# Scans and multiplications by C over pairs of states, a front with one PSUM bank, and constant biases, in a fused Mamba and mixture-of-experts layer

## The diff under test

- The decays of two states that follow one another go into the two banks of one PSUM tensor `[P, 2, L]`. There are two such tensors, four banks in all, where there were three single banks.
- VectorE scans both states in one instruction over 1024 elements. So that the second state starts from nothing, ScalarE writes a zero over the first decay of the second bank by a one-element copy, and its exponential covers the other 511.
- The multiplication by C covers both states as well. The states' ring `hc` holds three pairs, where it held six single ones.
- The bank that this takes comes from the front: `fp` is now one bank, so the transposes, input projections, dt projections and z projections of a sequence wait for each other's readers. The slots in which the steps stand are other ones.
- In the feed-forward net ScalarE's second copy (x + bias) is gone; VectorE adds that bias in its maximum (`leaky`).
- Biases that were columns of zeros, ones or an epsilon in SBUF are constants.

```diff
-NHC = 6
-NSS = 3
+NHC = 3
+NSS = 2
...
-        ss = [ctx.enter_context(nc.psum_tensor(f"ss{i}", [P, L], F32)) for i in range(NSS)]
+        ss = [ctx.enter_context(nc.psum_tensor(f"ss{i}", [P, 2, L], F32)) for i in range(NSS)]
...
-        fp = [ctx.enter_context(nc.psum_tensor(f"fp{i}", [P, L], F32)) for i in range(2)]
+        fp = ctx.enter_context(nc.psum_tensor("fp", [P, L], F32))
...
             def copy_f1(j):
...
                     nc.scalar.activation(f1[:, j, :], bp[j % 2][:, :], ACT.Identity, scale=SLOPE,
-                                         bias=f1_slope_b[:, j:j + 1])
-                    nc.scalar.activation(bp[j % 2][:, :], bp[j % 2][:, :], ACT.Identity,
-                                         bias=f1_b[:, j:j + 1]).then_inc(f1_copied, 1)
+                                         bias=f1_slope_b[:, j:j + 1]).then_inc(f1_copied, 1)
...
             def decay(s, k):
 
-                j, st = divmod(k, DS)
+                q, (j, st) = k // 2, divmod(k, DS)
+                both = ss[q % NSS]
                 if st == 0:
                     act.wait_ge(dt_ready, JT * s + j + 1)
-
-                held = used_before(k, NSS, UNITS)
-                if held % UNITS in POOL_UNITS:
-                    wait(act, scan_done, UNITS * s + held + 1)
-                else:
-                    wait(act, hc_ready, len(VECTOR_UNITS) * s + vector_done(held))
-                nc.scalar.activation(ss[k % NSS][:, :], dt[:, j, :], ACT.Exp, scale=a_neg[:, j, st:st + 1],
-                                     bias=zero_bias[:, 0:1]).then_inc(exp_done, 1)
+                if k % 2 == 0:
+
+                    held = used_before(q, NSS, PAIRS)
+                    if held % PAIRS in POOL_PAIRS:
+                        wait(act, scan_done, PAIRS * s + held + 1)
+                    else:
+                        wait(act, hc_ready, len(VECTOR_PAIRS) * s + vector_done(held))
+                    nc.scalar.activation(both[:, 0, :], dt[:, j, :], ACT.Exp, scale=a_neg[:, j, st:st + 1], bias=0.0)
+                    return
+
+                nc.scalar.activation(both[:, 1, 0:1], zero_bias[:, 0:1], ACT.Copy)
+                nc.scalar.activation(both[:, 1, 1:L], dt[:, j, 1:L], ACT.Exp, scale=a_neg[:, j, st:st + 1],
+                                     bias=0.0).then_inc(exp_done, 1)
...
             def x_in(j):
                 def step(s):
                     pe.wait_ge(h_ready, FT * (s + 1))
-                    if j >= 2:
-                        pe.wait_ge(conv_done, JT * s + j - 1)
-                    in_proj(fp[j % 2][:, :], j * P).then_inc(xin_full, 1)
+                    if j >= 1:
+                        pe.wait_ge(conv_done, JT * s + j)
+                    in_proj(fp[:, :], j * P).then_inc(xin_full, 1)
...
             def leaky(j):
                 def step(s):
                     dve.wait_ge(f1_copied, JT * s + j + 1)
-                    nc.vector.tensor_tensor(f1[:, j, :], f1[:, j, :], bp[j % 2][:, :], ALU.max).then_inc(f1_ready, 1)
+                    nc.vector.scalar_tensor_tensor(f1[:, j, :], bp[j % 2][:, :], f1_b[:, j:j + 1], f1[:, j, :],
+                                                   ALU.add, ALU.max).then_inc(f1_ready, 1)
...
-                nc.vector.tensor_tensor_scan(state, bank, bx[:, (k // 2) % NBX, k % 2, :], 0.0,
+                nc.vector.tensor_tensor_scan(flat(states), flat(decays), flat(bx[:, q % NBX, :, :]), 0.0,
                                              ALU.mult, ALU.add).then_inc(scan_done, 1)
...
-                nc.vector.tensor_tensor(hc[:, at % NHC, :], ss[k % NSS][:, :], c_bc[:, k % DS, :],
+                nc.vector.tensor_tensor(hc[:, at % NHC, :, :], ss[q % NSS][:, :, :], c_bc[:, st:st + 2, :],
                                         ALU.mult).then_inc(hc_ready, 1)
```

More of the change, by code:

```diff
@@ L68, in used_before, with vector_done, pool_done @@
     return k - ring if k >= ring else (total - 1 - k) // ring * ring + k - total
[L71 to L74, removed]
+POOL_PAIRS = [(j * DS + st) // 2 for j, starts in enumerate(ON_POOL) for st in starts]
+VECTOR_PAIRS = [q for q in range(PAIRS) if q not in POOL_PAIRS]
+POOL_LAG = NBX
 SUM_LAG = 5
[L78 to L87, removed]
+def vector_done(q):
+    s, at = divmod(q, PAIRS)
+    return s * len(VECTOR_PAIRS) + sum(p <= at for p in VECTOR_PAIRS)
+def pool_done(q):
+    s, at = divmod(q, PAIRS)
+    return s * len(POOL_PAIRS) + sum(p <= at for p in POOL_PAIRS)
 def summed_at(n):
-    late = [n - SUM_LAG + i for i in range(2)] if n - SUM_LAG in POOL_PAIRS else []
-    return ([] if n in POOL_UNITS else [n]) + late
+    first = n - SUM_LAG
+    late = [first, first + 1] if first % 2 == 0 and first // 2 in POOL_PAIRS else []
+    return ([] if n // 2 in POOL_PAIRS else [n]) + late
 SUM_ORDER = [k for n in range(UNITS) for k in summed_at(n)]
@@ L174, in scan_program @@
         bx = sb("bx", [P, NBX, 2, L])
-        hc = sb("hc", [P, NHC, L])
+        hc = sb("hc", [P, NHC, 2, L])
         hp = sb("hp", [P, NHP, 2, L])
@@ L539, in products, with pair_times_c @@
                     pool.wait_ge(bc_loaded[st // 4], 32 * (s + 1))
-                wait(pool, scan_done, UNITS * s + 2 * (used_before(q, NBX, PAIRS) + 1))
+                wait(pool, scan_done, PAIRS * s + used_before(q, NBX, PAIRS) + 1)
                 nc.gpsimd.tensor_tensor(bx[:, q % NBX, :, :], u[:, j, :].unsqueeze(1).to_broadcast([P, 2, L]),
                                         b_bc[:, st:st + 2, :], ALU.mult).then_inc(bx_ready, 1)
[L544 to L550, removed]
+                if q - POOL_LAG in POOL_PAIRS:
+                    pair_times_c(s, q - POOL_LAG)
+            def pair_times_c(s, q):
+                at, st = POOL_PAIRS.index(q), 2 * q % DS
+                pool.wait_ge(scan_done, PAIRS * s + q + 1)
                 both = hp[:, at % NHP, :, :]
@@ L554, in _ @@
             program(pool, prelude,
[L555 to L559, removed]
+                    front={27: [offset("x")], 63: [times_dt(0)]},
+                    gates={6: [times_dt(1)], 19: [times_dt(2), times_dt(3)], 57: [gate_y(0)], 59: [gate_y(1)], 63: [gate_y(2)]},
+                    back={3: [gate_y(3)], 16: [offset("1")], 36: [shift_x], 52: [offset("2")], 54: [scale_n2], 56: [residual], 60: [offset("3")],
+                          63: [scale_n3, shift_n3]},
+                    tail={28: [scatter(0)], 34: [scatter(1)], 38: [scatter(2), scatter(3)]},
                     scan=products)
@@ L629, in step @@
                         wait(act, y_gated, JT * s)
[L630 to L631 removed]
+                    nc.scalar.activation(zs[:, j, :], fp[:, :], ACT.Identity,
+                                         bias=0.0).then_inc(z_copied, 1)
                 return step
@@ L637, in copy_xdbl @@
                 wait(act, dt_full, JT * s)
[L638 to L643, removed]
+                nc.scalar.activation(x_dbl[:, :], fp[0:DTR + 2 * DS, :], ACT.Identity,
+                                     bias=0.0).then_inc(xdbl_ready, 1)
             def dt_abs(j):
@@ L707, in step @@
                     nc.scalar.activation(log_var[which][:, :], mv[which][:, :, 1], ACT.Ln,
-                                         bias=eps[:, 0:1]).then_inc(log_var_ready[which], 1)
+                                         bias=eps).then_inc(log_var_ready[which], 1)
                     act.wait_ge(log_var_ready[which], s + 1)
                     nc.scalar.activation(rstd[which][:, :], log_var[which][:, :], ACT.Exp, scale=-0.5,
-                                         bias=zero_bias[:, 0:1]).then_inc(root_ready[which], 1)
+                                         bias=0.0).then_inc(root_ready[which], 1)
                     act.wait_ge(root_ready[which], s + 1)
                     nc.scalar.activation(less[which][:, :], rstd[which][:, :], ACT.Identity, scale=-1.0,
-                                         bias=zero_bias[:, 0:1]).then_inc(less_ready[which], 1)
+                                         bias=0.0).then_inc(less_ready[which], 1)
                 return step
@@ new lines, in decay @@
+                nc.scalar.activation(both[:, 1, 1:L], dt[:, j, 1:L], ACT.Exp, scale=a_neg[:, j, st:st + 1],
+                                     bias=0.0).then_inc(exp_done, 1)
+            program(act, prelude,
+                    front={13: [next_modulation], 23: [root("x", LN_EPS_OUT)], 25: [nx[0], nx[1], nx[2]], 28: [nx[3]], 29: [hidden(0), hidden(1)],
+                           32: [tap(0)], 42: [tap(1)], 47: [tap(2)], 52: [tap(3)], 53: [silu_x], 56: [copy_xdbl], 61: [dt_abs(0)],
+                           62: [dt_relu(0), dt_exp(0)], 63: [dt_log(0)]},
+                    gates={3: [dt_abs(1)], 7: [dt_relu(1), dt_exp(1)], 8: [dt_log(1)], 9: [dt_abs(2)], 10: [dt_relu(2), dt_exp(2)], 11: [dt_log(2)],
+                           13: [dt_abs(3)], 14: [dt_relu(3)], 15: [dt_exp(3), dt_log(3)], 17: [copy_z(0)], 18: [skip(0)],
```

(135 more changed lines are left out.)

64 lines of the change are left out of this document (25 added, 39 removed).

## The program it belongs to

```python
xs = silu(conv(xs) + conv_b)
dt = softplus(dt_r @ dt_proj_w.T + dt_proj_b)
dA = exp(dt[..., None] * A)
dBx = dt[..., None] * Bm[:, :, None, :] * xs[..., None]
def step(h, inp):
    dA_t, dBx_t, C_t = inp
    h = dA_t * h + dBx_t
    y = jnp.einsum('bdn,bn->bd', h, C_t)
    return (h, y)
_, ys = jax.lax.scan(step, 0, (dA, dBx, Cm))      # along the 512 tokens
y = (ys + D * xs) * silu(z)
```

## Baseline

| what | value |
|---|---|
| median time | 1806.9 us |
| the profiled execution | 1808.66 us, span 1806.6 us |
| VectorE (DVE) busy | 1262.0 us, 70% of the span, 2108 instructions |
| GpSimd (POOL) busy | 1230.1 us, 68% |
| ScalarE (ACT) busy | 932.9 us, 52% |
| VectorE busy from 520 to 680 us | 151.25 of 160 us |
| GpSimd busy from 520 to 680 us | 135.56 of 160 us |
| ScalarE busy from 520 to 680 us | 109.97 of 160 us |

### Profiler output for the unedited kernel

The page is one execution under the profiler, slowest core; times in us unless marked ns, Lnnn a source line. Parts: engine busy times, 40 slices in busy tenths (PEclk is TensorE's granted clock), DMA queues, the critical chain, the costliest instruction groups (busy, mean ns, idle before and its releaser), DMA issues. The chain is left out here.

```text
span 1806.6 us, 24068 instructions
## 1 busy us (share of the span) xinstructions
PE 1530.5 (85%) x6298; PEld 984.2 (54%) x6299; DVE 1262.0 (70%) x2108; ACT 932.9 (52%) x1712; POOL 1230.1 (68%) x726
## 2 busy tenths in 40 slices
PE   4576898888888888899799798671799999999997
PEld 2132444434444444344254254341699999999996
DVE  2499999899899899899899899613233333333332
ACT  2565676676676685675675775321233333333332
POOL 0387878789789789788888879624355555555553
PEclk9598899899899899899899899775899999999998
DMA  3400500500600600600600500321832332232222
GB/s 119 199 0 1 222 0 18 217 24 1 233 21 3 235 12 12 234 6 18 234 6 18 213 15 18 141 103 59 249 60 52 55 57 54 52 57 54 55 52 36
DMA packets 62778, 145.37 MB, mean 80 GB/s; under 512 B 11526, under 2 KB 43680, under 8 KB 54392
## 3 DMA queue, kind: packets, MB, share of 16 engines
q1 hardware_dynamic: 42600, 108.20, 16.3%
q0 software_dynamic: 20112, 36.46, 9.5%
HBM read 121.85 MB, written 23.84 MB: 81 GB/s over the span
## 5 line engine op out<-in xcount | busy, mean ns | idle before, releaser
L542 POOL TENSOR_TENSOR bx<-u,wide 128x1024 f32<-128x1024 f32 x256 | 599.8, 2357 | 34.3 <-DVE ss L1149 28.6
L1149 DVE TENSOR_TENSOR_SCAN ss<-ss,bx 128x512 f32<-128x512 f32 x416 | 507.5, 1220 | 36.6 <-ACT ss L754 24.4
L754 ACT ACTIVATE ss<-dt,zero_bias,a_neg 128x512 f32<-128x512 f32 x512 | 392.3, 777 | 264.3 <-DVE hc L1163 252.4
L929 PE MATMUL ysum<-hc,ident 128*128 128x512 f32 x832 | 434.6, 646 | 82.1 <-DVE hc L1163 55.5
L1406 ACT ACTIVATE hidden<-up,b 128x128 f32<-128x128 f32 x568 | 177.4, 363 | 374.3 <-PE up L1432 374.3
L929 PEld LDWEIGHTS ysum<-hc,ident 128*128 128x128 f32 x832 | 155.6, 202 | 289.1 <-issue 149.6
L1375 POOL DMA_INDIRECT out<-result,tokens x71 | 163.1, 2297 | 199.7 <-DVE result L1496 188.7
L1163 DVE TENSOR_TENSOR hc<-ss,wide 128x512 f32<-128x512 f32 x416 | 284.1, 683 | 9.3
L1432 PEld LDWEIGHTS up<-rows_t,w 128*128 128x128 f32 x2272 | 266.6, 193 | 4.6 <-DVE tokens L1473 1.0
L1432 PE MATMUL up<-rows_t,w 128*128 128x128 f32 x2272 | 267.1, 276 | 0.6 <-DVE tokens L1473 0.6
L1446 PE MATMUL down<-w_all,hidden 128*128 x1136 | 256.9, 379 | 0.0
(11 more groups left out here) (159 smaller groups left out, 1773.6 us busy)
## 6 DMA issues: line engine op xcount, KB each, us to landing
wide<-bc SPq DMA_DIRECT2D x64, 1024.0 KB, 7.0
rows<-region POOLq DMA_DIRECT2D x71, 129.0 KB, 3.5
wide<-in_w SPq DMA_DIRECT2D x8, 1024.0 KB, 12.7
w_all<-in_w SPq DMA_DIRECT2D x8, 1024.0 KB, 6.5
f<-in_x SPq DMA_DIRECT2D x8, 512.0 KB, 8.5
x<-in_x SPq DMA_DIRECT2D x8, 512.0 KB, 3.5
mod_row<-mod_rows SPq DMA_DIRECT2D x8, 512.0 KB, 4.3
out<-x SPq DMA_DIRECT2D x8, 512.0 KB, 9.2
```

Of the source, the lines that this page charges most:

```text
L542: nc.gpsimd.tensor_tensor(bx[:, q % NBX, :, :], u[:, j, :].unsqueeze(1).to_broadcast([P, 2, L]), b_bc[:, st:st + 2, :], ALU.mult).then_inc ...
L754: nc.scalar.activation(ss[k % NSS][:, :], dt[:, j, :], ACT.Exp, scale=a_neg[:, j, st:st + 1], bias=zero_bias[:, 0:1]).then_inc(exp_done, 1)
L929: nc.tensor.matmul(ysum[:, :], ident[:, :], state, start=(st == 0), stop=(st == DS - 1)).then_inc(y_summed, 1)
L1149: nc.vector.tensor_tensor_scan(state, bank, bx[:, (k // 2) % NBX, k % 2, :], 0.0, ALU.mult, ALU.add).then_inc(scan_done, 1)
```

## Timing with the edit

The kernel now needs 0.70% less time.

The changed kernel takes 1792.74 us (median of four runs, 1790.09 to 1795.14) against 1806.31 us before. The ratio is 0.9930 with a 95% interval of 0.9905 to 0.9955, so it is faster, by about 14 us and not by 49.

A forecast was written before the change was run, and what follows sets the result against it. VectorE's stream of scans and multiplications by C was taken to set the pace. Starts saved (76 us) less 17 already overlapped, against 10 added by ScalarE, gave -49 us: 1758 us, range 1728 to 1795.

The forecast's parts named there:

- 59 had been forecast: Scanning part: the 76 us of saved VectorE instruction starts, less 17 us already overlapped, leave 59 us.
- VectorE sets the pace of the scanning.: Scanning part, to about 1150 us: VectorE, busy 151 of 160 us, sets the pace, with GpSimd next.
- An instruction's start is worth 165 ns, for the scan as for the multiplication (42 + 34 = 76 us).: VectorE in the scanning: 256 scans and 208 multiplications fewer, about 165 ns each, save 42 + 34 = 76 us.
- Only the multiplications' starts overlap (17 us off): VectorE in the scanning: about 0.08 us of each multiplication's start was already hidden, which takes 17 us off.
- the scan's term in the sum: VectorE in the scanning: 256 scans fewer, their starts worth 42 us.
- their term, 34 less 17: VectorE in the scanning: 208 multiplications fewer save 34 us, less 17 us of starts already overlapped.
- ScalarE, with pairs to fill, will hold the scans 10 us longer.: Scans waiting for ScalarE's exponentials and copy: 1 to 1.5 us added a sequence, about 10 us over eight.
- The front's single bank works a sequence ahead and should mostly hide.: Front: its projections, convolutions and dt steps take turns on one bank, but should mostly hide; no time was added.

## Review

### Why the prediction was wrong: the direction held, the size did not

The change was forecast to save 49 us and saved 14 (ratio 0.993). The main cause of so small a gain has two halves. First, the front now has one PSUM bank, and the first sequence's front, which runs before any scan, grew by 14 us: the first scan began at 86.1 us instead of 72.2. Giving that front alone a second bank for its convolutions brought the first scan to 73.1 us and the time to 1780.5 us, ratio 0.9858 (0.9835 to 0.9882). Second, about half of what is saved by merging two VectorE instructions had already been hidden: of 8.4 us a sequence by which the durations shrank, 4.3 us had lain under the end of the instruction before, so VectorE's busy time fell by 4.0 us a sequence, 32 us over eight where 59 had been forecast, and the scanning became 25.5 us shorter (first scan to the end of the last) and not 49.

- **VectorE sets the pace of the scanning.** Right. Its busy time fell from 131.4 to 127.4 us a sequence and the period from 139.1 to 136.0.

- **An instruction's start is worth 165 ns, for the scan as for the multiplication (42 + 34 = 76 us).** As a duration this was nearly right: a pair's scan is 153 ns shorter than two scans, a pair's multiplication 147 ns shorter than two. As time it was wrong, and this is the first step that failed. The durations of neighbours overlap: in both traces an instruction that does not wait for the one before it mostly starts 80 to 90 ns before that one ends. The Trainium skill, "Vector Engine (DVE) Microarchitecture Reference", section "Measured stream behaviour on trn2", gives about 75 ns as an instruction's fixed cost after queue overlap; the trace agrees, with 608 ns from a multiplication's start to the next instruction's for 512 elements and 1141 ns for 1024, which a line splits into 533 ns for the elements and 75 ns beside them.

- **Only the multiplications' starts overlap (17 us off).** Failed: that one overlap was read from the timeline, between a multiplication and the scan behind it, and was not looked for elsewhere. Scans are followed by other work as well, and there the next instruction starts 1130 ns after the start of a scan of 512 elements that takes about 1220, and 2197 ns after one of 1024 that takes 2287. What a merged scan saves there is 2 x 1130 - 2197 = 63 ns; where its own multiplication follows at once, some 50 ns, since from the first scan's start to the multiplication's it is 2.46 us with two short scans in a row and 2.41 with one long one. With the scans alone taken apart the changed kernel took 1796.8 us, ratio 0.9946 (0.9927 to 0.9965), some 3 us more (intervals that overlap), where the scan's term in the sum was 42. That run leaves the order in pairs as it is, and so shows what the merging of the scans is worth and not the pairing. With the multiplications alone taken apart it took 1802.0 us, ratio 0.9979 (0.9964 to 0.9995), some 9 us more, where their term, 34 less 17, was 17.

- **ScalarE, with pairs to fill, will hold the scans 10 us longer.** Failed in kind, with about the right size by chance. VectorE waited 19.4 us for exponentials in five steady sequences before and 3.2 us after, but other waits took their place. The one-element copy that each pair needs, estimated at 0.25 us, took 0.16. Here are VectorE's waits from 330 to 1010 us, before and then after (total us, times, longest us):

```profile
DVE ss L1149 <- ACT ss L754: 19.4, 13, 2.8
DVE slot_f L1104 <- PE bp L913: 6.9, 5, 1.5
DVE ss L1149 <- POOL bx L542: 4.1, 7, 1.2
```

```profile
DVE ss L1150 <- POOL bx L540: 6.4, 10, 1.1
DVE slot_f L1104 <- PE bp L914: 5.9, 5, 1.8
DVE logits L1062 <- PE bp L905: 5.8, 5, 2.0
DVE stats L999 <- PE bp L860: 4.8, 4, 3.1
DVE stats L999 <- PE bp L890: 4.3, 8, 0.7
DVE hp L1150 <- ACT ss L752: 3.2, 5, 0.7
```

  VectorE's idle time went from 7.8 to 8.6 us a sequence: between 6 and 7 us over eight. The faster exponentials (688 ns, from 777) are hardly why the waits for ScalarE went, nor do they carry the gain: with the biases as columns again the exponentials took 777 ns, VectorE waited 6.0 us for them in the same stretch, and the kernel took 1796.1 us, ratio 0.9941 (0.9918 to 0.9965). The new waits are for TensorE's results and GpSimd's products. Whether they come from the single bank, from the other slots of the steps or from pairs being handed over later was not tried; it is open, and small.

- **The front's single bank works a sequence ahead and should mostly hide.** Failed for the first sequence, and this is the second step that mattered. There is no scan beside that front, so each of its steps lies on the path to the first scan. With one bank a projection waits for the convolution of the group before it, and each of the last three groups takes 7.13 us. Of that, 3.75 us are the projection itself. The granted clock of TensorE beside the first, the second and the fourth projection is the third figure from the end in these lines (PEclk, as in the windows of the busy times):

```profile
35.00:37.30 2.30, 2.26 (x5) 0.68 (x4) 1.88 (x4) 0.00 (x0) 0.00 (x0) 1.00 0.00 0
43.20:47.00 3.80, 3.75 (x4) 1.17 (x4) 0.00 (x0) 0.00 (x0) 0.00 (x0) 0.50 0.21 70
...
57.40:61.30 3.90, 3.75 (x4) 1.17 (x4) 0.00 (x0) 0.00 (x0) 0.00 (x0) 0.50 0.00 0
```

  At 1.00 (2.4 GHz) the first projection took 1.98 us. After 5.97 and 3.38 us of waiting for a convolution the clock was 0.50 (1.2 GHz), and the same work took 3.75 us. So the four projections took 13.2 us in all, where they had taken 9.65, and the four channel groups went from 17.2 us (33.44 to 50.59) to 29.2 us (35.28 to 64.47).

Put together from the two profiled executions: +13.9 us at the start, -25.5 us in the scanning, -3.3 us behind it, -14.9 us in all. With two banks for the first front's convolutions, the change is worth 1.4%. What the scanning's 25 us are made of is shown only in part: with the scans, the multiplications or the biases put back alone the kernel took about 3, 9 and 2 us longer, 14 us together. The rest was not tried apart: the order in pairs, the other slots of the steps, the copy that is gone.

### What to carry to other kernels

Price a saved instruction by the distance from its start to the next one's start, in each surrounding in which it occurs, and not by the part of its duration that does not grow with size: here the durations shrank by 8.4 us a sequence and the busy time by 4.0. When a buffer is taken from a stage that "works ahead", look at the one pass of the pipeline in which nothing runs beside it: the first front, 72 of 1807 us before, grew by 14 us and so gave back half of what the scanning of eight sequences had gained. That pass can be treated by itself, since banks of later stages lie idle in it.

### What the runs showed of the hardware that was not expected

- A multiplication that takes the states of the scan right before it starts about 34 ns behind that scan's end (114 of 130 in five sequences before the change) or about 122 ns behind it (48 of 65 after); why the gap differs was not tried. A VectorE instruction that does not depend on the one before it mostly starts 80 to 90 ns ahead of that one's end. Only a part of an instruction's start costs time, and how much depends on what follows it.
- A scan of 1024 elements takes 2287 ns and one of 512 takes 1220, so the scan moves at 2.08 ns an element, twice the 1.05 ns of the multiplication (1219 and 683 ns).
- An exponential on ScalarE took 688 ns with a constant bias and 777 ns with a bias column. The Trainium skill, "ScalarE: Activation LUTs", section "What ACT_TABLE_LOAD costs", says that each operand of one value per partition adds about 93 ns; the trace agrees, with 89 ns.
